# The output stage takes its 192 gated channels as 128 rows and 64 rows in two column blocks

## The diff under test

The `g` buffers become two: `g` holds channels 0 to 127 on 128 partitions, and `g_rest` holds the remaining 64 channels, the first 512 columns of a step on partitions 0 to 63 and the next 512 on partitions 64 to 127. Each step has one load for the first and one for each column block of the second. The rectification becomes two instructions. TensorE multiplies 128 rows for each block, then 64 rows for each block, from the lower or the upper half of its rows; the weights of the 64 channels are there twice.

```diff
--- before.py
+++ after.py
@@ -635,13 +635,18 @@
 
     STEP = 1024
     RING, P_RING = 6, 4
+    BLOCK, MAIN = 512, 128
+    REST = HID - MAIN
     spans = [(at, min(STEP, GROW - at)) for at in range(0, GROW, STEP)]
+    loads = [1 + size // BLOCK for _, size in spans]
     with ExitStack() as ctx:
         sb = lambda name, shape: ctx.enter_context(nc.sbuf_tensor(name, shape, F32))
         sem = lambda name: ctx.enter_context(nc.semaphore(name))
         ps = ctx.enter_context(nc.psum_tensor("psD", [128, P_RING, STEP], F32))
-        w_out = sb("w_out", [DIM, 2, DIM])
-        g = sb("g", [DIM, RING, 2, STEP])
+        w_out = sb("w_out", [128, 2, DIM])
+        g = sb("g", [MAIN, RING, STEP])
+
+        g_rest = sb("g_rest", [STEP // BLOCK * REST, RING, BLOCK])
         xr = sb("xr", [DIM, RING, STEP])
         w_out_in = sem("w_out_in")
         g_in = [sem(f"gd_in{k}") for k in range(RING)]
@@ -657,16 +662,21 @@
                 k = n % RING
 
                 wait(sp, summed, n - RING + 1)
-                sp.dma_start(g[:, k, :, 0:size], dram(scratch["g"], at, [[GROW, DIM], [DIM * GROW, 2], [1, size]])).then_inc(g_in[k], 16)
+                sp.dma_start(g[:, k, 0:size], dram(scratch["g"], at, [[GROW, MAIN], [1, size]])).then_inc(g_in[k], 16)
+                for b in range(size // BLOCK):
+                    sp.dma_start(g_rest[b * REST:(b + 1) * REST, k],
+                                 dram(scratch["g"], MAIN * GROW + at + b * BLOCK, [[GROW, REST], [1, BLOCK]])).then_inc(g_in[k], 16)
                 wait(sp, out_st[k], 16 * (n // RING))
                 sp.dma_start(xr[:, k, 0:size], io["x_tiles"][:, at:at + size]).then_inc(x_in[k], 16)
 
         @block.scalar
         def _(act):
             def rectify(n):
-                act.wait_ge(g_in[n % RING], 16 * (n // RING + 1))
-                part = g[:, n % RING, :, 0:spans[n][1]]
-                act.activation(part, part, AF.Relu).then_inc(rectified, 1)
+                act.wait_ge(g_in[n % RING], 16 * sum(loads[n % RING:n + 1:RING]))
+                size = spans[n][1]
+                for part in (g[:, n % RING, 0:size], g_rest[0:size // BLOCK * REST, n % RING]):
+                    ins = act.activation(part, part, AF.Relu)
+                ins.then_inc(rectified, 1)
 
             rectify(0)
             for n, (at, size) in enumerate(spans):
@@ -683,9 +693,12 @@
             for n, (at, size) in enumerate(spans):
                 pe.wait_ge(rectified, n + 1)
                 wait(pe, added, n - P_RING + 1)
-                for c in range(0, size, 512):
-                    for kt in range(2):
-                        ins = pe.matmul(ps[0:DIM, n % P_RING, c:c + 512], w_out[:, kt], g[:, n % RING, kt, c:c + 512], start=(kt == 0), stop=(kt == 1))
+                for c in range(0, size, BLOCK):
+                    pe.matmul(ps[0:DIM, n % P_RING, c:c + BLOCK], w_out[:, 0], g[:, n % RING, c:c + BLOCK], start=True, stop=False)
+
+                for b in range(size // BLOCK):
+                    own = slice(b * REST, (b + 1) * REST)
+                    ins = pe.matmul(ps[0:DIM, n % P_RING, b * BLOCK:(b + 1) * BLOCK], w_out[own, 1], g_rest[own, n % RING], start=False, stop=True)
                 ins.then_inc(summed, 1)
 
         @block.vector
@@ -854,7 +867,7 @@
         "x_patches": patches.reshape(NPATCH // 2, 128, DIM).transpose(1, 0, 2),
         "x_tiles": tile_order(img),
         "w_in": w_in.T,
-        "w_out": w_out.T.reshape(2, DIM, DIM).transpose(1, 0, 2),
+        "w_out": np.stack([w_out.T[:128], np.concatenate([w_out.T[128:]] * 2)], 1),
         "filt": filt.reshape(C2, 40).T,
         "q3a": np.repeat(dw[0], 9, 0), "q3b": np.concatenate([dw3] * 9),
         "q5a": q5(np.repeat(dw[1], 25, 0)), "q5b": q5(np.concatenate([dw5] * 9)),
```

## The computation

```python
B, DIM, H, W = 4, 96, 256, 256; HID = 192; C2 = 384
def layer(x, w_in, w_dw, w_dw3, w_dw5, fft_filt, w_out):
    x = einsum('oc,bchw->bohw', w_in, x)             # 96 -> 384 channels
    x = irfft2(rfft2(patches8x8(x)) * fft_filt)      # filter in 8x8 patches
    x12 = dwconv3x3(x, w_dw)
    x1, x2 = x12[:, :192], x12[:, 192:]
    x = gelu(relu(dwconv3x3(x1, w_dw3))) * relu(dwconv5x5(x2, w_dw5))
    return einsum('oc,bchw->bohw', w_out, x)         # 192 -> 96 channels
out = x + layer(group_norm(x, groups=32), ...)
```

## Baseline

| what | value |
|---|---|
| median of 3 runs (lowest, highest) | 1241.24 us (1238.69, 1250.82) |
| the profiled execution: its time, and the span of its slowest core | 1242.3 us, 1240.8 us |
| busy share of the span: PE, PEld, DVE, ACT, POOL | 88%, 77%, 53%, 47%, 18% |
| mean rate of the transfers over the span | 233 GB/s |
| output stage: one of 8 matmul instructions of a step, mean | 667 ns |
| output stage: rectification of 96x2048, mean | 1885 ns |
| output stage: residual sum of 96x1024, mean | 1205 ns |

### Its profile

The page is one execution under the profiler, slowest core; times in us unless marked ns, Lnnn a source line. Parts: engine busy times, 40 slices in busy tenths (PEclk is TensorE's granted clock), DMA queues, the critical chain, the costliest instruction groups (busy, mean ns, idle before and its releaser), DMA issues. The chain is left out here.

```text
span 1240.8 us, 24970 instructions; the slowest of 8 cores (1225.8 to 1240.8 us)
## 1 busy us (share of the span) xinstructions
PE 1093.4 (88%) x7744; PEld 952.6 (77%) x7744; DVE 655.4 (53%) x826; ACT 577.1 (47%) x778; POOL 225.3 (18%) x805
## 2 busy tenths in 40 slices
PE   4765899994998999999997998999999999578787
PEld 4765899994898999999996997999999998122222
DVE  3566677761236666666664335666666665122222
ACT  3543666662224555555554233555555554334333
POOL 1110000001003333333332003333333332000000
PEclk9887899997899999999999898999999999789888
DMA  9992699999556989899888554899888995999997
GB/s 226 271 275 77 213 339 339 341 345 266 146 167 153 228 229 228 228 229 226 230 228 209 165 167 114 226 232 228 227 230 218 236 231 150 239 306 312 309 308 238
DMA packets 130193, 289.37 MB, mean 233 GB/s; under 512 B 26709, under 2 KB 51882, under 8 KB 130048
## 3 DMA queue, kind: packets, MB, share of 16 engines
q1 hardware_dynamic: 122896, 262.79, 77.1%
q0 software_dynamic: 3360, 11.80, 3.7%
q10 hardware_dynamic: 3808, 13.17, 2.9%
HBM read 194.70 MB, written 93.00 MB: 232 GB/s over the span
## 5 line engine op out<-in xcount | busy, mean ns | idle before, releaser
L505 PE MATMUL psC<-y_high,mat_high 128*128 128x256 f32 x1152 | 365.8, 318 | 7.5 <-DVE mat_low L588 7.5
L505 PE MATMUL psC<-y_high,mat_low 128*128 128x256 f32 x1152 | 345.2, 300 | 0.0
L505 PE MATMUL psC<-d,mat_high 128*128 128x256 f32 x1152 | 344.8, 299 | 0.0
L584 DVE TENSOR_TENSOR d<-d,y_high 128x1086 fp32r<-128x1086 f32 x192 | 247.9, 1291 | 138.3 <-POOL d_top L630 128.7
L505 PEld LDWEIGHTS psC<-y_high,mat_high 128*128 128x128 f32 x1152 | 222.1, 193 | 15.8 <-issue 8.0
L505 PEld LDWEIGHTS psC<-d,mat_high 128*128 128x128 f32 x1152 | 223.4, 194 | 0.0
L505 PEld LDWEIGHTS psC<-y_high,mat_low 128*128 128x128 f32 x1152 | 222.8, 193 | 0.0
L545 ACT CAST y_high<-d 128x1086 fp32r<-128x1086 f32 x192 | 209.4, 1091 | 11.9 <-DMA d<-y_d 11.1
L557 ACT ACTIVATE shared<-psC 128x272 f32<-128x272 f32 x192 | 76.5, 398 | 269.1 <-PE psC L512 269.1
L688 PE MATMUL psD<-g,w_out 96*96 96x512 f32 x268 | 137.6, 667 | 46.4 <-ACT g L669 40.1
L493 PE MATMUL psC<-feat,shared 112*128 112x192 f32 x768 | 135.7, 341 | 33.8 <-DMA shared<-in_basis 33.7
(11 more groups left out here) (86 smaller groups left out, 1163.5 us busy)
## 6 DMA issues: line engine op xcount, KB each, us to landing
d<-y_d SPq DMA_DIRECT2D x384, 271.8 KB, 4.6
y_d<-y SPq DMA_DIRECT2D x64, 544.0 KB, 5.5
g<-g_d SPq DMA_DIRECT2D x33, 768.0 KB, 20.1
shared<-in_basis SPq DMA_DIRECT2D x96, 224.0 KB, 2.9
g_d<-shared SPq DMA_DIRECT2D x192, 104.0 KB
y_d<-y SPq DMA_DIRECT2D x64, 272.0 KB, 5.0
xp<-in_x_patches SPq DMA_DIRECT2D x17, 768.0 KB, 12.2
xr<-in_x_tiles SPq DMA_DIRECT2D x33, 384.0 KB, 16.8
```

Of the source, the lines that this page charges most:

```text
L505: pe.matmul(out[:, j * NT:(j + NJ - 1) * NT].rearrange("p (j r) -> p j r", r=NT), mat[mk][:, t // 2 % 2, start:start + 128], view(parts[yk ...
L584: v.tensor_tensor(own.bitcast(F32R), own, y_high[:, t % H_RING, :, 0:USED].bitcast(F32), ALU.subtract).then_inc(low_set, 1)
```

## Timing with the edit

Change in run time: +0.41%.

| | before | after |
|---|---|---|
| median (lowest, highest) of 20 runs | 1241.42 us (1236.30, 1250.82) | 1246.11 us (1241.90, 1252.66) |
| ratio to before, 95% interval | | 1.0041, 1.0024 to 1.0058 |
| span of the slowest core in the profiled execution | 1240.8 us | 1240.3 us |
| output stage, first load issued to last residual sum, mean of 8 cores (from the trace) | 177.4 us | 182.5 us |

The change costs 0.41%, about 5 us. In some executions, of the kernel before too, four of the eight cores run at a lower granted clock and take longer; the ratios leave the clear cases out, and where a traced execution had such cores (0 to 3 of the run with three loads on neighbouring partitions, 0.91 of full clock against 0.94), its other four are read.

What follows compares the result with a forecast made beforehand. The prediction took transfers to bound the output stage, with TensorE and ScalarE savings off the path. To 1241 us it added some 3 us for 96 more packets a step over 34 steps: 1244 us, range 1226 to 1258.

Steps and rivals of the forecast that it cites:

- What bounds the stage: Output stage, 1058 us to the end: transfers set the pace at 307 GB/s; what TensorE and ScalarE save lies off the path.
- The sum of the prediction: Whole kernel: 1241 us plus 3 us for further packets gives 1244 us, with nothing taken off for TensorE or ScalarE.
- The term of 3 us: Output stage: 96 more packets a step over 16 engines, 14 ns each, 0.08 us a step, some 3 us over 34 steps.
- The two further loads a step: Output stage: two more issues bring 32 more small packets a step, counted within the 96 at 14 ns.
- The slower way: Output-stage loads: a 2 KB load costs as much as 4 KB, 31 us in all, about 1272 us; slower by over 1%: 0.16.
- The faster way: Output-stage g loads: 128 partitions load memory evenly, 96 unevenly; 10% quicker g load, about 1232 us; faster by over 1%: 0.16.

## Afterwards

### Why the number was right and the reason for it wrong

The forecast was 1244 us, 3 us slower, within 1%; measured were 1246.11 us, a ratio of 1.0041 (1.0024 to 1.0058).

**The main cause.** The two loads of the 64 remaining channels land on 64 neighbouring partitions each, 0 to 63 and 64 to 127, and the transfers, which were already full, slow down: the mean 4 KB load went from 228 to 237 ns. With the same loads, packets and DRAM addresses, but the two loads on every other partition of all 128, the kernel took 1235.10 us, ratio 0.9954: about 11 us less than the change, and less than the kernel before, with the mean 4 KB load at 220 ns. TensorE had more to do there, so the gain is not its doing.

**What bounds the stage: right in the main.** The prediction said that the transfers set the pace of the output stage and that what TensorE and ScalarE save lies off the path. After the change TensorE's busy time in 30 us fell from 23.34 to 20.18 and ScalarE's from 11.46 to 9.46, while the stage grew from 177.4 to 182.5 us on the mean of the cores. In the version with spread loads TensorE worked longer than in the changed kernel (132.5 against 120.3 us) and the kernel was faster. But not all of the saving lay off the path. On the chain of work that ended last, on the mean of the cores, TensorE held 34 us of the stage before and 19 after; transfers went from 120 to 134 us and the issuing of loads from 3 to 14. The sum of the prediction had neither the gain nor these losses.

**The term of 3 us: wrong.** The step that failed is that the change's whole price is its packets: 96 further packets a step at 14 ns each. With all of the `g` loads cut into 2 KB pieces on the old 96 partitions, 192 further packets a step and one further load, the kernel took 1241.41 us, ratio 1.0004 (0.9989 to 1.0019); at 14 ns it should have been 6 us slower, and 2.4 us is the most that the interval allows. That leaves about 1 us for the 96 of the change, and what stands in place of the 3 us is the landing of the two loads. The price was read from the mean durations of two kinds of stores. A few ns do show in the loads too (commonly 84 ns for 2 KB and 159 for 4 KB, so 9 ns are left over), but 70% of this stage's stores take the common 159 ns and only 34% of its 4 KB loads, whose mean is 228. Why the few ns are not seen in the time is not shown. That the sum came within 2 us of the measured 5 is luck.

**The two further loads a step: no cost found.** Three loads of `g` in place of one on the old layout cost 1.2% when two of them were contiguous sets of 48 partitions (ratio 1.0123) and nothing when they took every other partition, and every other row in DRAM with it (0.9976). The issuing of loads, 14 us of the chain in the changed kernel, was 7 in the version with spread loads, which issues as many.

**The slower way was rightly turned down.** It was that a 2 KB load costs as much as one of 4 KB, 31 us in all. They took 121 ns against 237 in the changed kernel.

**The faster way was dismissed on the wrong evidence.** The prediction gave little to the idea that the partitions of a load matter, because loads onto 128 partitions in the first stage ran no faster, 16.8 GB/s an engine against 17.6. That comparison looked at a load that is spread over all partitions, in another stage with other traffic; the change's new loads are those that are not spread. With one load of 64 rows of 4 KB onto partitions 0 to 63 the kernel was 1.5% slower than before, onto 64 to 127 0.8%; the same loads and multiplies, so the difference is the half on which they land. With the two loads of the change spread over all 128 partitions the kernel took 1235.10 us, near the 1232 us that the prediction put on this way; that evenness is the reason is not shown. The Trainium skill, page SBUF — State Buffer, section Door 1, says that a transfer's bandwidth depends on how many of the memory's 16 ports its partitions reach, and that partitions 0 to 63 and 64 to 127 have different ones. The runs agree in direction: the two loads took longer on one half each than spread over both, and the half with less other traffic costs less. The Trainium skill, page DMA: Bandwidth & Descriptors, section Rules for kernel authors, advises one 128-partition transfer in place of two onto disjoint halves. The runs agree that the halves do not pay (1.0041 of the time before); with two transfers, each spread, it was 0.9954, and the one transfer was not tried.

**What stays open.** The trace does not say which of the 16 engines wrote which partition, so how the shares of a 64-row load get in each other's way is not shown, only that packets take longer. Whether it is the half that matters or only that the partitions are neighbours is open too: contiguous loads of 48 rows on 0 to 47 and 48 to 95, which are no halves, were slow as well. Why the spread versions are faster than the kernel before, by 0.2 and 0.5%, was not tried.

### What to carry to other kernels

Where transfers are full, ask of every load not only how many bytes and packets it has, but on which partitions it lands: split a tile so that each piece still spreads over all partitions (every other row, with zero weights if TensorE needs it) rather than over one half. Do not price a further packet from a few ns of difference in durations: test it. And a forecast within its range is no proof of its reason: here 96 further packets a step were to cost 3 us, and more than twice as many, 208, were measured to cost at most 2.4.

### What the runs showed of the hardware

- With the same 64 rows of 4 KB loaded onto partitions 0 to 63 or 64 to 127, and the same multiplies, the kernel took 1.0153 or 1.0083 of the time before; in both the commonest 4 KB load took 159 ns, and the means from 1075 to 1215 us were 245 and 239 ns.
- Cutting 4 KB loads into 2 KB pieces, 192 more a step, left the kernel at 1.0004 of its time (0.9989 to 1.0019); a 2 KB load took 120 ns on the mean, a 4 KB load 230.
- Two 64-row float32 matmuls on the lower and the upper row half ran at the same time: 134 instructions kept TensorE busy for 39.5 us in the changed kernel. With both products in the lower half they took 77.3, as the view of lines of the kernel with one load onto partitions 0 to 63 shows:

```profile
L699 PE MATMUL psD<-g_rest,w_out 64*96 64x512 f32 x134 | 77.3, 702 | 0.0
```
